# A sparse-attention block on eight cores: scale steps and low halves moved ahead, selected values copied ahead of the loop, weights loaded from ScalarE's queue

## The chip, the cores and the metric

One Trainium2 chip, all 8 cores, one sequence of the batch on each, nothing exchanged between them. The metric is the device time in microseconds of the slowest core.

## The reference

Two residual steps for `x` of shape (8, 1024, 256), cut to what is computed:

```python
b, s, _ = x.shape                       # x is layer-normed first
q = _rope(x @ Wq, HD)                   # 16 heads of 16
k = _rope(x @ Wk, HD)
v = x @ Wv
kb = k.reshape(b, nb, CB, -1) + pe      # blocks of 16 keys, 64 blocks
ck = einsum('bnkd,k->bnd', kb, wk_comp) # compressed keys; cv the same of v
sc = einsum(q4, ck4) * SCALE            # out_comp: softmax over whole past blocks
imp = sc.mean(axis=(1, 2))
_, top_idx = top_k(imp, 2)              # first 8 rows of each of two blocks
ss = einsum(q4, ks4) * SCALE            # out_sel: softmax over those 16 keys
sw = einsum(q4, k4) * SCALE             # out_win: softmax over the last 64 keys
g = softmax(xn @ Wg + bg)
out = g[...,0:1]*out_comp + g[...,1:2]*out_sel + g[...,2:3]*out_win
x = x + out @ Wo + bo
x = x + (layernorm(x) @ CB.T) * (SCB / 127) + bias
```

## The kernel before

Each core has 8 tiles of 128 rows (`T`). Every engine has one instruction stream, written by hand as a list of steps, and waits on counting semaphores. There is no scheduler: the order in the code is the order on the engine.

Products are taken exactly enough by splitting numbers in two float16 halves, a high and a low one. **`projections`** is the rope loop, one pass a tile. TensorE projects q and k of a tile (`project_qk`, L406). ScalarE copies them, scaled by 1/std (`keep_qk`). VectorE multiplies by the cosines (`rope_cos`), GpSimd by the sines (`sin_products`), and VectorE sums the two (`rope_add`, L1033) into `roped`. ScalarE writes the high halves (`high`), VectorE the low ones (`low`, L1038 and L1039, into `nat_q` and `nat_k`). TensorE turns the halves of the tile (`turn_halves`, eight transposes each for q and k, L432 and L438), sums the queries for the importance (L449) and adds the tile's part of the compressed keys (`compress_keys`, L457). VectorE and ScalarE copy the turned halves into `k_stack` and `q_stack`. Ahead of it are the means and their subtraction for a pair of tiles (`means`, L396, and `centre`) and the statistics of a pair. The halves need a scale, a power of two from bounds on the norms of all weights: ScalarE squares the weights in three parts (L815), TensorE sums them over the partitions (`sum_norms`, L423), and `find_scales` on VectorE is a chain of eight small steps, each behind the one before.

**`selection`** finds the two blocks, projects values and gates (`project_vg`, L417), gathers the selected keys (`gather_keys`) and values (`gather_values`, L569), computes the compressed values (`compress_values`) and begins with the scores by rows, of which only each row's maximum is kept: `row_window` and `row_cs` on TensorE, `reduce_window` (L1181) and `reduce_cs` on VectorE, `split_maxima` on GpSimd, `turn_maxima` (L625) on TensorE and `copy_maxima` on ScalarE. There are 16 groups (`GROUPS`), half of a tile's heads each.

**`attention`** runs over the groups: scores by columns on TensorE (`window_columns`, `cs_columns`), exponentials on ScalarE (L912, L913, L921, L922), low halves of the probabilities on VectorE (L1197) and GpSimd, the weighing of the values (`weigh_values`, L684 on), and the output projection and the feed-forward step of finished tiles. `keep_clock` (L748) is filler: matmuls whose result nobody reads, in passes 1 to 3 and after the last pass. In pass 0 VectorE and ScalarE split the compressed values in two halves (`compressed_values`), and ScalarE copies the selected values (`selected_values`).

All input transfers are issued by SP, in one order: the first pair of `x_t` (x transposed), `w_in` for q and k in two pieces, the first pair of `x_in`, the value part of `w_in`, tables, `w_cols`, `pe_sb`, then the other pairs and the late operands.

PSUM has eight banks; the means stand in bank 6, as do later the sums of the compressed values (`CV_BANK`).

## Time and profile before

| | |
|---|---|
| median of 3 runs | 182.57 us (182.24 to 184.54) |
| the profiled execution | 181.24 us |
| its span, slowest core (7) | 179.5 us, the eight cores 173.4 to 179.5 us |
| busy, TensorE / VectorE / ScalarE / GpSimd | 86% / 68% / 59% / 55% of the span |
| TensorE on the chain of work that ended last | 63% of the span |
| transfers | 7.12 MB, nearly all input in the first 20 us |

### The profile page before, as it was taken

What the parts mean: (1) busy time and instruction counts of PE and PEld (TensorE: products, weight loads), DVE (VectorE), ACT (ScalarE), POOL (GpSimd) and SP (SyncE); (2) the same over time, 40 slices, a digit from 0 to 9 for tenths busy, and PEclk for the clock granted to TensorE, in tenths of its full rate; (3) what the DMA queues carried; (4) which work ended last, traced back from release to release, by engine and by line L of the source; (5) the groups of instructions that cost most, each with busy time, mean ns of one, the idle gap of its engine ahead of it and who ended that gap; (6) DMA issues with size and microseconds to landing.
All of it is one profiled execution on the core that took longest, in us unless ns stands there. A gap on an engine that the chain in (4) does not pass through costs nothing.

```text
span 179.5 us, 5473 instructions; the slowest of 8 cores (173.4 to 179.5 us)
## 1 busy us (share of the span) xinstructions
PE 155.2 (86%) x2236; PEld 100.2 (56%) x2236; DVE 121.9 (68%) x282; ACT 105.4 (59%) x171; POOL 98.0 (55%) x185
## 2 busy tenths in 40 slices
PE   1798299878699996979899999999999999988794
PEld 1344266544476663435676656766666665666672
DVE  0259977887665756134787889899987863856631
ACT  3234527876664622255788777877888666688100
POOL 8867826863012733301345659577495943848722
PEclk9999979999999999657699999999999786999999
DMA  5999400000002200200200000001010000020000
GB/s 82 259 351 206 103 0 5 2 0 2 0 0 50 62 4 3 64 5 1 67 3 6 6 8 3 5 5 36 5 36 6 8 29 6 1 65 4 29 29 29
DMA packets 8038, 7.12 MB, mean 40 GB/s; under 512 B 3093, under 2 KB 6885, under 8 KB 8014
## 3 DMA queue, kind: packets, MB, share of 16 engines
q1 hardware_dynamic: 8014, 6.78, 14.7%
q8 instruction: 17, 0.28, 0.6%
q14 instruction: 7, 0.06, 0.1%
HBM read 4.49 MB, written 1.05 MB: 31 GB/s over the span
## 4 chain that ended last, share of the span: by engine, by line
PE 63%; DVE 10%; issue 8%; ACT 8%; POOL 5%; DMA 3%; SPq 0%; POOLq 0%; DVEq 0%; ACTq 0%
PE ps L684 7%; PE ps L406 6%; PE ps L721 5%; PE ps L731 4%; PE ps L417 3%; DMA w_in<-in_w_in 3%; PE ps L657 3%; PE ps L638 3%; PE ps L659 3%; POOL rope_s L1310 3%; PE ps L432 2%; PE ps L508 2%; PE ps L692 2%; PE ps L438 2%; PE ps L642 2%
## 5 line engine op out<-in xcount | busy, mean ns | idle before, releaser
L1359 POOL TENSOR_TENSOR cs_lo<-probs,cs_hi 128x512 f16<-128x512 f32 (+1 forms) x16 | 19.4, 1214 | 22.8 <-ACT probs L922 22.7
L1197 DVE TENSOR_TENSOR win_lo<-ps,win_hi 128x1024 f16<-128x1024 f32 x16 | 19.6, 1224 | 11.0 <-ACT ps L913 11.0
L912 ACT ACTIVATE win_hi<-ps,p_bias,score_scale 128x1024 f16<-128x1024 f32 x16 | 19.2, 1202 | 11.3 <-PE ps L642 6.9
L1181 DVE TENSOR_REDUCE neg_max<-ps 128x8 f32<-128x1024 f32 x16 | 19.5, 1217 | 6.1 <-PE ps L512 4.7
L1310 POOL TENSOR_TENSOR rope_s<-qk,tables 128x256 f32<-128x256 f32 x16 | 13.4, 858 | 10.4 <-ACT qk L788 10.4
L913 ACT ACTIVATE ps<-ps,p_bias,score_scale 128x1024 f32<-128x1024 f32 x16 | 18.7, 1168 | 0.0
L406 PE MATMUL ps<-w_in,x_t 128*128 128x512 f32 x32 | 17.4, 671 | 1.3 <-DMA w_in<-in_w_in 1.3
L1315 POOL TENSOR_TENSOR v_pair<-values,v_pair 128x256 f16<-128x256 f32 x8 | 5.3, 668 | 20.0 <-ACT gate L788 17.3
L684 PEld LDWEIGHTS ps<-v_half,win_hi 128*64 128x64 f16 x256 | 13.0, 113 | 4.0 <-issue 3.7
L684 PE MATMUL ps<-v_half,win_hi 128*64 128x17 f16 (+1 forms) x256 | 14.5, 179 | 0.8 <-issue 0.8
L684 PE MATMUL ps<-v_pair,win_hi 128*64 128x17 f16 (+1 forms) x256 | 14.5, 179 | 0.0
L684 PE MATMUL ps<-v_pair,win_lo 128*64 128x17 f16 x128 | 13.7, 178 | 0.0
L684 PE MATMUL ps<-v_half,win_lo 128*64 128x17 f16 x128 | 13.7, 178 | 0.0
L1190 DVE TENSOR_REDUCE neg_max<-ps 128x8 f32<-128x64 f32 (+7 forms) x16 | 7.2, 452 | 9.4 <-PE ps L547 5.9
L788 ACT ACTIVATE qk<-ps,rstd 128x512 f32<-128x512 f32 x8 | 5.5, 687 | 12.9 <-PE ps L406 11.6
L684 PEld LDWEIGHTS ps<-v_pair,win_hi 128*64 128x64 f16 x256 | 13.1, 113 | 0.0
L922 ACT ACTIVATE probs<-ps,p_bias,score_scale 128x512 f32<-128x512 f32 (+1 forms) x16 | 12.7, 796 | 0.0
L684 PEld LDWEIGHTS ps<-v_pair,win_lo 128*64 128x64 f16 x128 | 12.7, 114 | 0.0
L921 ACT ACTIVATE cs_hi<-ps,p_bias,score_scale 128x512 f16<-128x512 f32 (+1 forms) x16 | 12.7, 792 | 0.0
L684 PEld LDWEIGHTS ps<-v_half,win_lo 128*64 128x64 f16 x128 | 12.7, 114 | 0.0
L432 PE MATMUL ps<-halves,nat_q 128*128 128x128 f16 x64 | 5.1, 225 | 8.3 <-DVE nat_k L1039 8.3
L1347 POOL TENSOR_SCALAR neg_lim<-neg_max 128x24 f32<-128x24 f32 x16 | 4.7, 293 | 13.0 <-issue 6.3
(214 smaller groups left out, 458.5 us busy)
## 6 DMA issues: line engine op xcount, KB each, us to landing
x_t<-in_xt SPq DMA_DIRECT2D x4, 256.0 KB, 5.8
x_in<-in_x SPq DMA_DIRECT2D x4, 256.0 KB, 6.2
out<-values SPq DMA_DIRECT2D x8, 128.0 KB, 1.9
v_half<-v_pair SPq DMA_DIRECT2D x7, 136.0 KB, 2.4
w_in<-in_w_in SPq DMA_DIRECT2D x2, 256.0 KB, 5.1
w_out<-in_w_out SPq DMA_DIRECT2D x1, 512.0 KB
q_stack<-max_rows SPq DMA_DIRECT2D x32, 6.0 KB
rows_all<-in_rows SPq DMA_DIRECT2D x1, 385.5 KB
```

Source lines behind the costliest of these rows:

```text
L406: last = pe.matmul(ps[:, t % 2, :], x_t[:, c, tile_cols(t)], w_in[:, c, 0:2 * D], start=c == 0, stop=c == DC - 1)
L432: last = pe.transpose(halves_of(slice(0, P), QT_BANK, HP * P)[:, j * P:(j + 1) * P], nat_q[:, t % 2, 2 * j:2 * j + 2].rearrange("p h r -> ...
L684: pe.matmul(heads[g * WIN:(g + 1) * WIN, 2 * j + b, 0:width], p[:, s, b, at], v[:, t, h, part], start=j == 0 and b == 0 and n == 0, stop=F ...
L721: last = pe.matmul(ps[:, output_bank(t), 0:D], attn_t[:, t % 2, c, :], w_out[:, c, 0:D], start=c == 0, stop=c == DC - 1)
L912: act.activation(win_hi[:, i % 3], scores, ACT.Exp, bias=p_bias[:], scale=score_scale[:])
L913: act.activation(scores, scores, ACT.Exp, bias=p_bias[:], scale=score_scale[:]).then_inc(s_pw, 1)
L921: act.activation(cs_hi[:, i % 3, at], scores, ACT.Exp, bias=p_bias[:], scale=score_scale[:])
L922: act.activation(probs[:, i % 2, at], scores, ACT.Exp, bias=p_bias[:], scale=score_scale[:]).then_inc(s_pc, 1)
L1181: dve.tensor_reduce(neg_max[:, i, 0], row_window_banks(i).rearrange("p b (h k) -> p b h k", h=G), AX.X, ALU.max, negate=True).then_inc(s_r ...
L1197: dve.tensor_tensor(win_lo[:, i % 3], ps[:, WCOL_BANK:WCOL_BANK + 2, :], win_hi[:, i % 3], ALU.subtract).then_inc(s_lw, 1)
L1310: last = pool.tensor_tensor(by_head(rope_s[:, t % 2], 2 * H)[:, :, e::2], by_head(qk[:, t % 2], 2 * H)[:, :, 1 - e::2], s, ALU.mult)
L1359: pool.tensor_tensor(cs_lo[:, i % 3, at], probs[:, i % 2, at], cs_hi[:, i % 3, at], ALU.subtract).then_inc(s_lc, 1)
```

## The change

- SP no longer issues the weights and the two small operands. ScalarE's stream begins with them (`load_weights`): q/k weights in two pieces, `pe_sb`, `w_cols`, value weights.
- TensorE runs five matmuls of 128 columns on constants ahead of the first means and three behind (`raise_clock`). It projects tiles 0 and 1 in a row, then sums the norms. The parts of `pe` in the compressed keys and values are computed first in their accumulation and no longer last or in between, and the means get bank 3. Value tile 0 is projected in the last pass of the rope loop. In `selection` the turn of tile 7 goes ahead of the spread of the importance.
- VectorE: the first half of `find_scales` is a step of its own (`bound_scales`), which runs with `copy_norms` ahead of the first rope sum. `low(t - 1)` goes ahead of `rope_add(t)`, and `centre(2)` moves by a tile.
- GpSimd: the value block weights and the value deviations move one tile later; the maxima of group 1 are split ahead of the low halves of value tile 6.
- `compress_values(7)` and `gather_values` move from pass 0 of the loop to the end of `selection`, and so do `compressed_values` (VectorE, ScalarE) and `selected_values` (ScalarE), which stand ahead of the first exponentials. Pass 0 gets three filler matmuls behind a wait for the last selected value.

```diff
-        CK_BANK, QT_BANK, KT_BANK, MEAN_BANK, SMALL_BANK = 2, 4, 5, 6, 7
+        CK_BANK, QT_BANK, KT_BANK, MEAN_BANK, SMALL_BANK = 2, 4, 5, 3, 7
...
-            for c in range(DC):
-                sp.dma_start(w_in[:, c, 0:2 * D], w_in_d[c * P:(c + 1) * P, 0:2 * D]).then_inc(s_w_in, 16)
...
-            sp.dma_start(w_in[:, :, 2 * D:], w_in_d.rearrange("(c p) n -> p c n", p=P)[:, :, 2 * D:]).then_inc(s_wv_in, 16)
...
-            sp.dma_start(w_cols[:], cols_d).then_inc(s_small, 16)
-            sp.dma_start(pe_sb[:], pe_d).then_inc(s_small, 16)
...
             def compress_keys(t):
-                pe.wait_ge(s_rope, t + 1)
                 if t == 0:
...
-                last = pe.matmul(ps[0:NCS, CK_BANK, 0:D], block_wk[:, block_cols(t)], roped[:, t % 2, D:], start=t == 0, stop=False, skip_group_check=True)
-                if t == T - 1:
-                    last = pe.matmul(ps[0:NCS, CK_BANK, 0:D], pe_wk[:], pe_sb[:], start=False, stop=True, skip_group_check=True)
-                last.then_inc(s_ck, 1)
+                    pe.matmul(ps[0:NCS, CK_BANK, 0:D], pe_wk[:], pe_sb[:], start=True, stop=False, skip_group_check=True)
+                pe.wait_ge(s_rope, t + 1)
+                pe.matmul(ps[0:NCS, CK_BANK, 0:D], block_wk[:, block_cols(t)], roped[:, t % 2, D:], start=False, stop=t == T - 1,
+                          skip_group_check=True).then_inc(s_ck, 1)
+            def start_values():
+                pe.wait_ge(s_bwv, 6)
+                pe.matmul(ps[:, CV_BANK, 0:D], pe_wv[:].rearrange("p b n -> p (b n)"), pe_sb[:], start=True, stop=False, skip_group_check=True)
+                pe.matmul(ps[:, CV_BANK, D:], pe_wx[:], pe_sb[:], start=False, stop=False, skip_group_check=True)
...
             def compress_values(t):
...
-                if t == 0:
-                    pe.wait_ge(s_bwv, 6)
...
-                    last = pe.matmul(ps[:, CV_BANK, 0:D], block_wv[:, t * P:(t + 1) * P], values[:, t], start=t == 0, stop=False, skip_group_check=True)
+                    last = pe.matmul(ps[:, CV_BANK, 0:D], block_wv[:, t * P:(t + 1) * P], values[:, t], start=False, stop=False, skip_group_check=True)
...
-                if t == 0:
-                    last = pe.matmul(ps[:, CV_BANK, 0:D], pe_wv[:].rearrange("p b n -> p (b n)"), pe_sb[:], start=False, stop=False, skip_group_check=True)
-                    last = pe.matmul(ps[:, CV_BANK, D:], pe_wx[:], pe_sb[:], start=False, stop=False, skip_group_check=True)
...
+            def raise_clock(n):
+                for _ in range(n):
+                    pe.matmul(ps[:, 1, 0:P], over_d[:], ones[:], start=True, stop=True)
             def projections():
+                pe.wait_ge(s_const, 1)
+                raise_clock(5)
...
-                for t in range(T + 1):
+                raise_clock(3)
+                project_qk(0)
+                project_qk(1)
+                sum_norms()
+                means(1)
+                for t in range(2, T + 1):
...
-                    if t == 0:
-                        sum_norms()
-                        means(1)
-                    if t >= 2:
-                        turn_halves(t - 2)
-                        sum_queries(t - 2)
-                    if t in (1, 3):
-                        means((t + 3) // 2)
-                    if t:
-                        compress_keys(t - 1)
+                    else:
+                        project_vg(0)
+                        start_values()
+                    if t == 2:
+                        compress_keys(0)
+                        means(2)
+                    turn_halves(t - 2)
+                    sum_queries(t - 2)
+                    if t == 3:
+                        means(3)
+                    compress_keys(t - 1)
...
             def row_window(i):
...
             def selection():
-                project_vg(0)
+                project_vg(1)
...
-                project_vg(1)
+                turn_halves(T - 1)
...
-                turn_halves(T - 1)
...
+                compress_values(7)
+                gather_values()
...
             def mean_of_ffn_weights():
...
                     if k:
...
-                    if k == 0:
-                        compress_values(7)
-                        gather_values()
-                    elif k < 4:
+                    if 0 < k < 4:
...
                     if k + 2 < GROUPS:
...
                     if k + W_EARLY < GROUPS:
...
+                    if k == 0:
+                        pe.wait_ge(s_csv, 7)
+                        keep_clock(MISC_BANK, 3)
...
                     if k + 1 < GROUPS:
...
             def scaled(o, i, scale):
...
+            def load_weights():
+                for c in range(DC):
+                    act.dma_start(w_in[:, c, 0:2 * D], w_in_d[c * P:(c + 1) * P, 0:2 * D]).then_inc(s_w_in, 16)
+                act.dma_start(pe_sb[:], pe_d).then_inc(s_small, 16)
+                act.dma_start(w_cols[:], cols_d).then_inc(s_small, 16)
+                act.dma_start(w_in[:, :, 2 * D:], w_in_d.rearrange("(c p) n -> p c n", p=P)[:, :, 2 * D:]).then_inc(s_wv_in, 16)
             def keep_qk(t):
...
+                if t == 1:
+                    act.wait_ge(s_norm_w, 1)
...
                 keep_values(6)
                 copy_maxima(1)
                 keep_values(7)
+                compressed_values()
+                selected_values()
             def copy_maxima(i):
                 act.wait_ge(s_mt_ps, i + 1)
...
                     if k == 0:
                         act.wait_ge(s_gsub, 3)
                         act.activation(gate[:], gate[:], ACT.Exp).then_inc(s_gexp, 1)
-                        compressed_values()
-                        selected_values()
+            load_weights()
             act.wait_ge(s_const, 1)
             act.activation(den[:, 0, 0:1], p_bias[:], ACT.Exp)
             projections()
...
-            def find_scales():
+            def bound_scales():
...
                 dve.scalar_tensor_tensor(bound[:], bound[:], 4.0 * 2.0 ** -53 / RANGE ** 2, bound_cs[:], ALU.mult, ALU.mult).then_inc(s_scale, 1)
+            def find_scales():
...
                 for t in range(T):
                     rope_cos(t)
                     if t == 0:
+                        copy_norms()
+                        bound_scales()
                         centre(1)
+                    if t == 2:
+                        centre(2)
                     if t >= 2:
                         stack_k(t - 2)
+                    if t >= 1:
+                        low(t - 1)
                     rope_add(t)
                     if t == 0:
-                        copy_norms()
                         find_scales()
                         pair_statistics(1)
-                    if t >= 1:
-                        low(t - 1)
-                    if t == 1:
-                        centre(2)
                     if t == 2:
                         pair_statistics(2)
                     if t == 3:
...
                 reduce_window(5)
                 reduce_cs(2)
                 reduce_window(6)
+                compressed_values()
                 gate_logits()
             def reduce_window(i):
...
                     if k:
                         combine(k - 1)
                     if k == 0:
-                        compressed_values()
                         gates()
                     if k + W_EARLY < GROUPS:
                         reduce_window(k + W_EARLY)
...
             block_weights()
             for t in range(T):
                 sin_products(t)
-                if t == 0:
+                if t == 1:
                     value_block_weights()
-                if t == 1:
                     deviations(1)
+                if t == 2:
                     value_deviations(0)
                     value_deviations(1)
-                if t == 2:
                     value_ones()
                 if t == 3:
                     deviations(2)
...
             values_low(4)
             split_maxima(0)
             values_low(5)
+            split_maxima(1)
             values_low(6)
-            split_maxima(1)
             values_low(7)
             for k in range(GROUPS + 1):
                 if k:
```

TensorE at the start of the program (`over_d` and `ones` are constants), before:

```order
L396 MATMUL ps<-x_t,over_d 128x256 x2
L406 MATMUL ps<-w_in,x_t 128x512 x2
L423 MATMUL ps<-norm_sq,ones 128x8
L396 MATMUL ps<-x_t,over_d 128x256 x2
L406 MATMUL ps<-w_in,x_t 128x512 x2
L396 MATMUL ps<-x_t,over_d 128x256 x2
L457 MATMUL ps<-roped,block_wk 80x256
L406 MATMUL ps<-w_in,x_t 128x512 x2
L432 MATMUL ps<-halves,nat_q 128x128 x8
```

and now:

```order
L473 MATMUL ps<-ones,over_d 128x128 x5
L391 MATMUL ps<-x_t,over_d 128x256 x2
L473 MATMUL ps<-ones,over_d 128x128 x3
L401 MATMUL ps<-w_in,x_t 128x512 x4
L418 MATMUL ps<-norm_sq,ones 128x8
L391 MATMUL ps<-x_t,over_d 128x256 x2
L401 MATMUL ps<-w_in,x_t 128x512 x2
L451 MATMUL ps<-pe_sb,pe_wk 80x256
L453 MATMUL ps<-roped,block_wk 80x256
L391 MATMUL ps<-x_t,over_d 128x256 x2
L427 MATMUL ps<-halves,nat_q 128x128 x8
L433 MATMUL ps<-halves,nat_k 128x128 x8
```

The eight short matmuls are new, both projections stand in a row, and the first turn (`halves<-nat_q`) has the means of pair 2 and the third projection ahead of it.

VectorE from the cosine product of tile 1 (`ps<-ps,rstd,tables`) on, before:

```order
L1025 SCALAR_TENSOR_TENSOR ps<-ps,rstd,tables 128x512
L1033 TENSOR_TENSOR roped<-ps,rope_s 128x512
L1038 SCALAR_TENSOR_TENSOR nat_q<-roped,scales,nat_q 128x16x16
L1039 SCALAR_TENSOR_TENSOR nat_k<-roped,scales,nat_k 128x16x16
L977 TENSOR_TENSOR x_t<-x_t,ps 128x2x256
L1025 SCALAR_TENSOR_TENSOR ps<-ps,rstd,tables 128x512
L1043 COPY k_stack<-ps 128x8x128
L1033 TENSOR_TENSOR roped<-ps,rope_s 128x512
L1038 SCALAR_TENSOR_TENSOR nat_q<-roped,scales,nat_q 128x16x16
```

and now, where the low halves (`nat_q`, `nat_k`) have gone ahead of the rope sum (`roped`):

```order
L1045 SCALAR_TENSOR_TENSOR ps<-ps,rstd,tables 128x512
L1058 SCALAR_TENSOR_TENSOR nat_q<-roped,scales,nat_q 128x16x16
L1059 SCALAR_TENSOR_TENSOR nat_k<-roped,scales,nat_k 128x16x16
L1053 TENSOR_TENSOR roped<-ps,rope_s 128x512
L1045 SCALAR_TENSOR_TENSOR ps<-ps,rstd,tables 128x512
L995 TENSOR_TENSOR x_t<-x_t,ps 128x2x256
L1063 COPY k_stack<-ps 128x8x128
L1058 SCALAR_TENSOR_TENSOR nat_q<-roped,scales,nat_q 128x16x16
L1059 SCALAR_TENSOR_TENSOR nat_k<-roped,scales,nat_k 128x16x16
L1053 TENSOR_TENSOR roped<-ps,rope_s 128x512
```

ScalarE from the gate of the last value tile to the second group's exponentials, before:

```order
L788 ACTIVATE gate<-ps,rstd 128x3
L912 ACTIVATE win_hi<-ps,p_bias,score_scale 128x1024
L913 ACTIVATE ps<-ps,p_bias,score_scale 128x1024
L785 ACTIVATE max_rows<-ps 48x128
L921 ACTIVATE cs_hi<-ps,p_bias,score_scale 128x512
L922 ACTIVATE probs<-ps,p_bias,score_scale 128x512
L952 ACTIVATE gate<-gate 128x24
L785 ACTIVATE cs_parts<-ps 64x8x16 x2
L785 ACTIVATE x_parts<-x_values 128x2x8x16
L785 ACTIVATE cs_parts<-ps 16x16x16 x2
L912 ACTIVATE win_hi<-ps,p_bias,score_scale 128x1024
```

and now:

```order
L796 ACTIVATE gate<-ps,rstd 128x3
L793 ACTIVATE cs_parts<-ps 64x8x16 x2
L793 ACTIVATE x_parts<-x_values 128x2x8x16
L793 ACTIVATE cs_parts<-ps 16x16x16 x2
L931 ACTIVATE win_hi<-ps,p_bias,score_scale 128x1024
L932 ACTIVATE ps<-ps,p_bias,score_scale 128x1024
L793 ACTIVATE max_rows<-ps 48x128
L940 ACTIVATE cs_hi<-ps,p_bias,score_scale 128x512
L941 ACTIVATE probs<-ps,p_bias,score_scale 128x512
L971 ACTIVATE gate<-gate 128x24
L931 ACTIVATE win_hi<-ps,p_bias,score_scale 128x1024
```

The copies into `cs_parts` and `x_parts` stand ahead of the first group's exponentials and no longer ahead of the second's.

## Rows read from the trace of the kernel before

**Rows 1.** Cores view: span and mean granted clock of one core, median of a die

```profile
core 7: 179.5 us, clock 0.933
die 0 (median of its cores): 177.4 us, clock 0.950
```

**Rows 2.** Chain of waits of core 7: start us, us, what

```profile
1.72 5.42 DMA w_in<-in_w_in
...
135.95 1.13 PE ps L721 x4
...
140.94 2.01 PE ps L731 x4
...
147.77 2.02 PE ps L721 x4
...
154.77 1.13 PE ps L731 x4
```

**Rows 3.** TensorE in time, 0 to 40 us: start, us, instructions, idle before

```profile
7.27 3.75 PE L406 MATMUL ps<-w_in,x_t 128*128 128x512 f32 x4 [1.28 <-DMA w_in<-in_w_in]
...
12.31 1.88 PE L406 MATMUL ps<-w_in,x_t 128*128 128x512 f32 x4
...
21.29 0.82 PE L432 MATMUL ps<-halves,nat_q 128*128 128x128 f16 x8 [4.09 <-DVE nat_k L1039]
...
24.04 2.36 PE L406 MATMUL ps<-w_in,x_t 128*128 128x512 f32 x4
```

**Rows 4.** Windows: busy us (instructions) by engine, granted clock, transfers' share, GB/s

```profile
0.00:5.00 5.00, 1.08 (x3) 0.90 (x4) 0.43 (x6) 1.49 (x2) 4.47 (x14) 1.00 0.53 98
5.00:10.00 5.00, 3.72 (x7) 1.44 (x5) 1.96 (x6) 2.02 (x6) 3.51 (x7) 1.00 0.97 280
...
20.00:25.00 5.00, 3.71 (x22) 2.91 (x23) 4.50 (x9) 2.28 (x4) 3.33 (x5) 0.66 0.06 7
...
75.00:80.00 5.00, 3.59 (x44) 1.84 (x37) 1.68 (x4) 1.51 (x2) 0.73 (x3) 0.50 0.26 59
```

**Rows 5.** Group of the page for the turns of the query halves

```profile
L432 PE MATMUL ps<-halves,nat_q 128*128 128x128 f16 x64 | 5.1, 225 | 8.3 <-DVE nat_k L1039 8.3
```

**Rows 6.** TensorE in time, 40 to 96 us

```profile
46.59 0.62 PE L432 MATMUL ps<-halves,nat_q 128*128 128x128 f16 x8 [2.52 <-DVE nat_k L1039]
...
49.80 0.38 PE L449 MATMUL ps<-nat_q,ones_h 128*80 128x256 f16 x2
...
57.26 1.14 PE L417 MATMUL ps<-w_in,x_t 128*128 128x259 f32 x4
...
71.74 0.24 PE L625 MATMUL ps<-halves,neg_parts 128*48 128x128 f16 x1 [1.49 <-POOL neg_parts L1352]
```

**Rows 7.** ScalarE in time, third of the weights squared

```profile
9.32 0.63 ACT L815 ACTIVATE qk<-w_in 128x512 f32<-128x512 f32 x1 [0.76 <-DMA w_in<-in_w_in]
```

**Rows 8.** Transfers: KB of each, median us to landing

```profile
w_in<-in_w_in SPq DMA_DIRECT2D x2, 256.0 KB, 5.1
...
w_in<-in_w_in SPq DMA_DIRECT2D x1, 259.0 KB, 6.6
```

**Rows 9.** VectorE in time, start

```profile
14.19 0.15 DVE L998 TENSOR_SCALAR norm_all<-ps 128x8 f32<-128x8 f32 x1
...
19.15 0.69 DVE L1033 TENSOR_TENSOR roped<-ps,rope_s 128x512 f32<-128x512 f32 x1
```

**Rows 10.** TensorE of core 4, its first turn of halves

```profile
20.89 0.62 PE L432 MATMUL ps<-halves,nat_q 128*128 128x128 f16 x8 [1.12 <-DVE nat_k L1039]
```

**Rows 11.** GpSimd in time, low halves of value tile 6

```profile
70.05 0.67 POOL L1315 TENSOR_TENSOR v_pair<-values,v_pair 128x256 f16<-128x256 f32 x1 [4.42 <-ACT gate L788]
```

**Rows 12.** VectorE in time, the reduction of window 6

```profile
76.04 1.22 DVE L1181 TENSOR_REDUCE neg_max<-ps 128x8 f32<-128x1024 f32 x1 [1.78 <-PE ps L512]
```

**Rows 13.** ScalarE in time, second group's exponentials

```profile
86.81 1.20 ACT L912 ACTIVATE win_hi<-ps,p_bias,score_scale 128x1024 f16<-128x1024 f32 x1
```

**Rows 14.** TensorE in time, the turn of group 3's maxima

```profile
89.72 0.28 PE L625 MATMUL ps<-halves,neg_parts 128*48 128x128 f16 x1
```

## The prediction

> **What bounds the kernel now.** I read the cores first: the time is that of the slowest core, and the profiled core 7 spans 179.5 us against 177.4 us in the middle of its neighbours, at a lower granted clock [rows 1]. Part of core 7's span is its own. The chain of waits, read next, shows where: from 135.95 to 140.94 us one pass of the attention loop takes 5.0 us, the next two take 6.8 and 7.0 us with the same instructions [rows 2]; that is two passes at half clock, 3.8 us that the edit neither causes nor cures.
>
> Then the page's groups and the windows. The loop from 92 us on is a stream of TensorE work with hardly a gap, and its order after the first pass is unchanged. So what the change can win lies ahead of 90 us, in four places. (a) The start: core 7 waits 5.42 us for the q/k weights [rows 2], and projects tile 0 in 3.75 us where tile 1 takes 1.88 us [rows 3], the same four passes at the two clock levels. (b) TensorE waits 4.09 us before the first turn of halves, for `nat_k` of tile 0, and finds the clock at half behind it, 0.66 in the stretch [rows 3, 4]. (c) All turns of halves together wait 8.3 us for `nat_k` [rows 5], so 4.2 us fall in the rest of the rope loop, the last of them 2.52 us [rows 6]. (d) Between 70 and 90 us: a wait of 1.49 us for the second group's maxima, then 0.50 of clock from 75 to 80 us [rows 4, 6], and half clock once more behind 86 us. This last stretch is the largest loss.
>
> **Start, weights from ACT's queue.** Before, SP issues the first `x_t` pair, both q/k weight pieces, `x_in`, the v weights, tables and the small operands in a row. Now ACT issues five of these transfers beside SP, while ACT has nothing else to do until the weights are there. The transfers are busy with bytes, not with issuing: share 0.97 at 280 GB/s from 5 to 10 us [rows 4]. ACT squares the last third of the weights at 9.32 us, just when they land [rows 7]; it keeps q and k of tile 0 only behind that. If the two queues share the transfers half and half, 788 KB of SP's stand beside the 788 KB of weights when the v weights end (from 256.0, 256.0 and 259.0 KB a piece [rows 8]), 1576 KB against some 1283 KB before: at 280 to 350 GB/s about 1 us later than 9.3 us. The warm-up (eight short matmuls ahead of and behind the means) fills the wait from 1.2 us, so tile 0 should be projected in 1.9 us instead of 3.75 us; but ACT then waits for the v weights, so this 1.9 us is hidden. I count the start at nothing on tile 0: 1.9 us at most if the v weights land no later, a loss of 1 us if they do and nothing hides it.
>
> The trace shows one load queue alone, so it can't tell whether two of them move more; only 0.53 of the transfers' time is used from 0 to 5 us, at 98 GB/s [rows 4], so there is room, and that is the first rival below. The Trainium skill (DMA: Bandwidth & Descriptors, section Issuing engines are not separate DMA queues) states that DMAs of all issuers interleave on the same 16 engines and that a second issuer only saves the issue time. By that rule the sum below stands and the first rival is out; no run of this case has two issuers yet.
>
> **Scale steps and low halves moved ahead.** VectorE's row from the end of the first rope sum: copy of the norms at 14.19 us, the bounds to 14.97 us, then the remaining steps, the statistics of the next pair, the cosine product and at 19.15 us the rope sum of tile 1 (0.69 us), and only then the low halves, whose end frees TensorE at 21.29 us [rows 3, 9]. Now the first 0.78 us of it stand ahead of the first rope sum, in a place where VectorE has 0.4 us of wait, and the low halves stand ahead of the second rope sum: 0.6 us (its pitch in the row) gone. Together 1.4 us: the first turn near 19.9 us. Later by up to 1 us if the v weights are; for that and for the 0.4 us of the moved steps that is not hidden I keep 0 to 1.4 us as bounds and take 1.4, because the second projection (unhindered by sum_norms and means) brings ACT's second copy forward by some 2 us, and the sine product with it.
> TensorE, which now does the third projection later and the means of pair 2 just ahead of the turn, has a gap of 1 to 2 us where it had 4.09. Core 4 had a gap of 1.12 us at this place and stayed at full clock, its turn taking 0.62 us against core 7's 0.82 us [rows 10, 3]. So the clock stays: turn 0 to the end of projection 3 runs from 21.29 to 26.40 us [rows 3], 5.1 us, and the same work takes 3.4 us at full clock in the next tile. 1.7 us, 0 if the clock falls anyway. **Start in all: 3.1 us** (bounds -1 to 5).
>
> **Rope loop.** Low halves ahead of the rope sum bring each turn 0.6 us forward, but put the sum, which the projection two tiles on waits for, 0.8 us back. Of the 4.2 us of waiting [rows 5, 3] the last 2.52 us is the clearest: low halves of tile 6 wait for a rope sum of tile 7 which itself waits for GpSimd; without it they could start about 1.1 us earlier. Bounds 0 and 4.2 us; I take **2.0 us**, near the middle, since VectorE works nearly without a hole here and can't give everything back. What was nearly late, and is next: VectorE itself.
>
> **Selection.** Two matmuls of `pe` against the value weights, about 1 us, leave the path and run where TensorE would wait for tile 6; the turn of tile 7 (0.9 us) moves under the importance sums. VectorE's stacking of tile 7 then limits the first window rows. From the end of the last query sum (49.80 + 0.38 us) to the value projection behind the key gather (57.26 us) [rows 6]: 7.1 us becomes about 5.9. **1.2 us** (0 to 2).
>
> **Maxima of group 1.** GpSimd took the low halves of tile 6 first and stood 4.42 us idle for them until 70.05 us [rows 11], while the maxima that it had to split next were there at some 68.3 us. Now they go first (0.9 us), ready ahead of TensorE's arrival at 71.74 - 1.49 = 70.25 us. The wait of **1.5 us** goes [rows 6]; the low halves of tile 6 then start when ACT has them, as before.
> With that gap closed I expect no fall behind it, and the work from 71.74 us to the end of the reduction at 77.26 us [rows 6, 12] runs at full speed: 4.3 us of matmuls become some 2.6, **1.7 us**; 0 if it falls anyway.
>
> **Start of the loop.** Values of tile 7 and the gather of selected values now run while VectorE reduces the last window, instead of between the first and second group. The price: on ACT five copies and a wait for VectorE stand ahead of the first exponentials. Count from the end of that reduction (77.26 us before): products 0.4, ACT's copies 0.9, VectorE's difference 0.45, ACT's selected copies 0.83, so the first exponentials start at +2.7 us where they started at +1.2. But group 2's maxima are no longer behind the gather: exponentials 2.25, copy 0.2, the next pair 1.4, exp 0.15, and the second group's start at +6.9 us instead of 86.81 - 77.26 = 9.55 [rows 12, 13]. TensorE's third turn of maxima stood at 89.72 us [rows 14], +12.5 us, behind 1.9 us of filler and 1.6 us of weighing at half clock; I get +10.3. **2.2 us** (bounds -1 and 3.5). The new filler (three matmuls, 1.2 us at full clock) lies in a wait for VectorE and costs nothing; the wait ahead of it holds up nobody who isn't waiting for ACT too.
>
> **Sum.** 3.1 + 2.0 + 1.2 + 1.5 + 1.7 + 2.2 = 11.7 us. The profiled execution took 181.24 us (span 179.5), so 169.5 us; it lies 1.3 us under the median of 182.57 us, so the forecast is 170.9 us.
>
> **Rivals.**
> Two queues move more. If the idle half of the transfers' first 5 us is used, the v weights land by 8.3 us instead of 10.3, ACT keeps tile 0 as soon as it is projected, and everything behind it comes 2 us earlier: 168.9 us. Chance 0.08.
> The clock falls at the loop's start. In the new order TensorE has two holes there: about 0.6 us ahead of the filler and 2.1 us after it, until VectorE has the first low window. For it: before, the hole of 1.49 us was followed by a fall [rows 6, 4]. Against: the second hole comes behind a stretch at full work. A fall costs the 1.7 us again and some 0.3 more: 172.9 us. Chance 0.22.
> The first transfers come later: 1.3 us on the q/k weights (256 KB more ahead of them at 200 GB/s) and 1 us on `x_t`, so that warm-up and means are apart and the clock isn't won: 2.3 us, 173.2 us. Chance 0.09.
> VectorE is the bound of the rope loop: low halves first, and the sum's lateness eats all; with a share of the loop start gone, 4 us less than my sum: 174.9 us. Chance 0.11.
> The change hardly does what it says: every wait removed shows up as the next one, and only the maxima wait (1.5 us) and part of a clock stretch stay: 179.5 us. Chance 0.06.
> Slower: the clock falls inside the loop. Passes 4 to 15 have no filler. Core 7 shows the price, 1.9 us a pass [rows 2], in two passes. If the new phase between engines at the loop's entrance kept small holes open in every pass, twelve passes would cost 23 us; above six passes at half clock more than core 7 has now (11.7 / 1.9) it turns the sign, and with ten it stands near 190 us. Against it: all passes but two run at their 5.0 us on this core [rows 2]. Chance 0.04.
>
> **Chances and range.** Forecast 0.40. Under 2% (3.7 us, about what a measurement of this kernel can tell from no change) are the fifth rival and 0.02 of the fourth's tail: 0.08. Faster by more: 0.88. Slower: 0.04. The range goes from 166 us (every upper bound half used, 5 us more) to 178 us, which takes in the first four rivals with the random two passes of core 7.
>
> **What would show it.** First turn of halves near 20 us with a gap of 2 us or less and clock 1.00 from 20 to 25 us; tile 0 projected in 1.9 us; the last query sum near 45 us; no wait of TensorE for `neg_parts` of group 1; clock 1.00 where 0.50 stood from 75 to 80 us; ACT's second exponentials some 7 us behind the end of the seventh window reduction. I am wrong if the clock row shows a new fall behind the filler, or if the waits for `nat_k` in the rope loop come back as waits for the rope sum.

## The result and the profile after

| | before | after |
|---|---|---|
| median of the runs, us | 182.70 (182.24 to 184.54, 4 runs) | 176.84 (176.25 to 180.09, 4 runs) |
| profiled execution, us | 181.24 | 177.26 |
| its slowest core's span, us | 179.5 (core 7) | 175.5 (core 3) |

The ratio after to before is 0.9645, 95% interval 0.9556 to 0.9735: faster by 5.9 us of the 11.8 us forecast. The range held it; half of the gain is missing. The two profiled executions differ by 4.0 us only, since that of before lies 1.5 us under its median.

The cores view of after comes first. Seven of eight cores are alike, and core 6, which alone kept its clock at the start, is 6.3 us ahead of core 3.

```profile
core 3: 175.5 us, clock 0.951
...
core 6: 169.2 us, clock 0.980
```

**The start.** The chain of waits of core 3, 0 to 30 us (start us, us, what), against [rows 2]:

```profile
2.84 11.48 DMA w_in<-in_w_in
...
15.06 0.58 ACT qk L796
...
16.62 0.77 DVE bound L1022
...
18.77 0.61 DVE roped L1053
...
19.52 3.75 PE ps L401 x4
```

The wait is now for the value weights, not for those of q and k. ScalarE squares their third as soon as they land, in time of that engine (start, us, instruction, idle before):

```profile
14.34 0.63 ACT L832 ACTIVATE qk<-w_in 128x512 f32<-128x512 f32 x1 [4.69 <-DMA w_in<-in_w_in]
```

That is 9.32 us in [rows 7]. Over the eight cores it was 9.3 to 10.0 us (median 9.8) before and is 12.1 to 14.3 us (median 12.8) after. The first means, too, start at 4.7 to 6.8 us where they stood at 3.5 to 3.9. The transfers of after (KB of each, median us from issue to landing) and its queues (packets, MB, share), against [rows 8]:

```profile
q1 hardware_dynamic: 7278, 5.98, 12.5%
q10 hardware_dynamic: 736, 0.81, 1.9%
...
w_in<-in_w_in ACTq DMA_DIRECT2D x1, 259.0 KB, 11.5
```

TensorE of core 3 from 0 to 60 us, against [rows 3, 6]:

```profile
1.31 2.50 PE L473 MATMUL ps<-ones,over_d 128*128 128x128 f32 x10 [1.31 <-DVE ones_h L990]
...
6.80 2.08 PE L391 MATMUL ps<-x_t,over_d 128*128 128x256 f32 x4 [3.00 <-DMA x_t<-in_xt]
...
9.95 4.44 PE L401 MATMUL ps<-w_in,x_t 128*128 128x512 f32 x8
...
19.52 3.75 PE L401 MATMUL ps<-w_in,x_t 128*128 128x512 f32 x4 [2.99 <-DVE roped L1053]
...
26.91 1.06 PE L427 MATMUL ps<-halves,nat_q 128*128 128x128 f16 x8
...
42.44 0.62 PE L427 MATMUL ps<-halves,nat_q 128*128 128x128 f16 x8 [0.49 <-DVE nat_k L1059]
...
51.95 0.41 PE L444 MATMUL ps<-nat_q,ones_h 128*80 128x256 f16 x2
```

The warm-up runs, and the first two projections take 4.44 us for eight passes, nearly full clock. Then TensorE has no work until the rope sum of tile 0. Both projections stood in a row, so nothing is left for this hole of 2.99 us. The third projection finds the clock at half, 3.75 us. The first turn of halves starts at 26.91 us (median of the cores 25.4) against 21.29 us (median 21.4), at the half level. From there the kernel catches up: the 8.3 us of waits for `nat_k` [rows 5] have shrunk to one of 0.49 us, and the last query sum is at 51.95 us on this core, 50.55 in the median against 49.9 before.

Windows of core 3 (length, busy us of PE, PEld, DVE, ACT, POOL with the number of instructions, granted clock, transfers' share, GB/s), against [rows 4]:

```profile
0.00:5.00 5.00, 2.50 (x10) 2.21 (x10) 0.43 (x6) 1.38 (x2) 4.47 (x14) 1.00 0.46 123
5.00:10.00 5.00, 3.19 (x11) 2.84 (x12) 1.05 (x3) 1.44 (x5) 3.48 (x6) 1.00 1.00 252
10.00:15.00 5.00, 4.39 (x9) 1.57 (x8) 1.22 (x7) 0.66 (x3) 1.49 (x3) 1.00 1.01 288
15.00:20.00 5.00, 1.81 (x7) 1.40 (x8) 4.10 (x10) 1.22 (x3) 4.28 (x7) 0.85 0.86 229
20.00:25.00 5.00, 5.00 (x8) 1.58 (x7) 4.63 (x15) 2.82 (x5) 2.23 (x5) 0.50 0.04 6
...
75.00:80.00 5.00, 4.58 (x66) 2.73 (x62) 2.38 (x8) 3.33 (x7) 0.36 (x2) 1.00 0.20 45
80.00:85.00 5.00, 2.91 (x67) 1.92 (x68) 3.78 (x8) 4.55 (x7) 1.15 (x1) 0.83 0.25 57
85.00:90.00 5.00, 5.00 (x73) 3.41 (x69) 2.99 (x7) 1.62 (x4) 1.42 (x4) 0.50 0.02 5
```

The clock is 1.00 where 0.50 stood from 75 to 80 us, as forecast, and 0.50 ten microseconds later. TensorE of core 3 there:

```profile
78.47 1.56 PE L756 MATMUL ps<-w_out,x_t 128*128 128x256 f32 x6 [0.42 <-ACT cs_parts L793]
...
82.12 0.41 PE L646 MATMUL ps<-q_stack,k_stack 54*128 54x64 f16 x16 [2.09 <-DVE win_lo L1219]
```

The turns of the maxima of groups 1 and 3 on core 7, the core of [rows 6, 14]:

```profile
69.08 0.24 PE L633 MATMUL ps<-halves,neg_parts 128*48 128x128 f16 x1
...
85.98 0.30 PE L633 MATMUL ps<-halves,neg_parts 128*48 128x128 f16 x1
```

The wait of 1.49 us for `neg_parts` is gone, here and on every core. In its place, behind the new filler, stands one of 2.09 us for VectorE's first low window, and the clock falls behind it on all eight cores.

### The profile page after: what moved, and what is told of

Same layout as the page of the kernel before. It is cut to its first block, busy times and chain, and to the rows that moved or that the text cites. A ratio compares the mean times of both kernels' runs of the same rounds, so it can differ in the third digit from the quotient of the medians.

```text
span 175.5 us, 5515 instructions; the slowest of 8 cores (169.2 to 175.5 us)
## 1 busy us (share of the span) xinstructions
PE 156.5 (89%) x2258; PEld 103.5 (59%) x2258; DVE 122.1 (70%) x282; ACT 105.5 (60%) x171; POOL 98.4 (56%) x185
## 4 chain that ended last, share of the span: by engine, by line
PE 64%; DVE 10%; ACT 8%; DMA 7%; issue 6%; POOL 2%; ACTq 1%; POOLq 0%; DVEq 0%
PE ps L692 7%; DMA w_in<-in_w_in 7%; PE ps L401 6%; PE ps L729 4%; PE ps L739 3%; PE ps L412 3%; PE ps L646 3%; PE ps L515 3%; PE ps L665 3%; PE ps L667 2%; PE ps L519 2%; PE ps L700 2%; PE ps L427 2%; PE ps L453 2%; PE ps L433 2%
## 5 line engine op out<-in xcount | busy, mean ns | idle before, releaser
L692 PEld LDWEIGHTS ps<-v_half,win_hi 128*64 128x64 f16 x256 | 13.3, 115 | 3.3 <-issue 3.0
L692 PEld LDWEIGHTS ps<-v_pair,win_hi 128*64 128x64 f16 x256 | 13.3, 115 | 0.0
L1336 POOL TENSOR_TENSOR v_pair<-values,v_pair 128x256 f16<-128x256 f32 x8 | 5.3, 667 | 13.3 <-ACT gate L796 13.3
L941 ACT ACTIVATE probs<-ps,p_bias,score_scale 128x512 f32<-128x512 f32 (+1 forms) x16 | 12.8, 797 | 0.0
L401 PEld LDWEIGHTS ps<-w_in,x_t 128*128 128x128 f32 x32 | 6.8, 220 | 9.2 <-issue 5.4
L739 PE MATMUL ps<-w_out,x_t 128*128 128x256 f32 x32 | 9.0, 405 | 1.9 <-ACT x_t L793 1.9
L729 PE MATMUL ps<-w_out,attn_t 128*128 128x256 f32 x32 | 9.0, 405 | 1.6 <-ACT attn_t L793 1.6
```

What stands on the lines that cost most here:

```text
L401: last = pe.matmul(ps[:, t % 2, :], x_t[:, c, tile_cols(t)], w_in[:, c, 0:2 * D], start=c == 0, stop=c == DC - 1)
L692: pe.matmul(heads[g * WIN:(g + 1) * WIN, 2 * j + b, 0:width], p[:, s, b, at], v[:, t, h, part], start=j == 0 and b == 0 and n == 0, stop=F ...
L729: last = pe.matmul(ps[:, output_bank(t), 0:D], attn_t[:, t % 2, c, :], w_out[:, c, 0:D], start=c == 0, stop=c == DC - 1)
L739: last = pe.matmul(ps[:, output_bank(t), 0:D], x1_t[:, t % 2, c, :], w_out[:, c, D:], start=c == 0, stop=c == DC - 1)
L941: act.activation(probs[:, i % 2, at], scores, ACT.Exp, bias=p_bias[:], scale=score_scale[:]).then_inc(s_pc, 1)
```

## Experiments

The kernel before gave 182.85 us in the runs beside e1 to e4 (181.61 to 183.54), 183.14 beside e5 to e8 (179.96 to 184.74) and 182.59 beside e9 to e12 (179.93 to 183.72), seven runs each. Times are medians.

### Which queue loads the weights, and does the warm-up help?

**e1_weights_on_sp**, run again as **e12_weights_on_sp_again**: after with the five transfers back in SP's row, in the order of before.

```diff
             load_xt(0)
+            for c in range(DC):
+                sp.dma_start(w_in[:, c, 0:2 * D], w_in_d[c * P:(c + 1) * P, 0:2 * D]).then_inc(s_w_in, 16)
             load_x(0)
+            sp.dma_start(w_in[:, :, 2 * D:], ...).then_inc(s_wv_in, 16)
             sp.dma_start(tables[:], consts["tables"]).then_inc(s_tables, 16)
+            sp.dma_start(w_cols[:], cols_d).then_inc(s_small, 16)
+            sp.dma_start(pe_sb[:], pe_d).then_inc(s_small, 16)
...
-            load_weights()
```

> The changed kernel, with the five weight and operand transfers back in SP's stream in the order of before. Theory A (the second queue costs the start: in the changed kernel the v weights land near 13 to 14 us instead of 9.4, the first x_t pair at 5 to 6.8 us instead of 3.6): v weights again near 9.4 us, first turn of halves near 20 us instead of 25 to 27, time near 172 us. Rival B (the rope loop is bound by VectorE and gives the lateness back): first turn earlier all the same, but the last query sum within 1.5 us of the changed kernel's 52 us, time 175.5 to 177 us.

Measured: 195.19 us (174.73 to 197.36, 5 runs). In four of the five executions between two and six cores had a mean clock of 0.77 to 0.81 and spans of 185 to 196 us, while the others ended at 167 to 173 us; so the median tells nothing of the queue. The fifth, 174.73 us, is the profiled one: value weights at 8.9 to 10.1 us, first turn at 21.5 to 24.4, last query sum at 45.7 to 49.4. The clock still fell at the start (0.50 to 0.70 from 15 to 20 us).

> The first experiment once more: the changed kernel with all weights in SP's stream, warm-up kept, filler of three. Its time swung between 174.7 and 197 us, with some cores at a mean clock near 0.78. If this belongs to the kernel, half of the executions again show cores at 0.76 to 0.82 and 190 us and more; if it was the chip at that time, all lie within 173.5 to 176 us.

Measured: 176.20 us (174.45 to 191.55, 4 runs); one execution had cores at 0.80 to 0.82, the other three took 174.45 to 177.24 us. So the low clock comes back in this kernel, but not in most of its executions. Without the cores at low clock, the queue is worth some 2 us with the warm-up in place; the ranges overlap (174.45 to 177.24 against 176.25 to 180.09), so this is weaker than what e2 shows.

**e2_qk_only_on_act**: only the q/k weights stay with ScalarE.

```diff
             load_x(0)
+            sp.dma_start(w_in[:, :, 2 * D:], ...).then_inc(s_wv_in, 16)
             sp.dma_start(tables[:], consts["tables"]).then_inc(s_tables, 16)
+            sp.dma_start(w_cols[:], cols_d).then_inc(s_small, 16)
+            sp.dma_start(pe_sb[:], pe_d).then_inc(s_small, 16)
...
-                act.dma_start(pe_sb[:], pe_d).then_inc(s_small, 16)
-                act.dma_start(w_cols[:], cols_d).then_inc(s_small, 16)
-                act.dma_start(w_in[:, :, 2 * D:], ...).then_inc(s_wv_in, 16)
```

> The changed kernel, with only the q/k weights on ScalarE's queue; v weights on SP behind the first x_in, then tables and small operands. Theory A, if what hurts is that ScalarE's later transfers share with SP's bulk: v weights near 10.5 us, first turn near 22 us, time near 173.5 us. If it is the x_t pair that is delayed by sharing: no better than the changed kernel, 176 to 177 us. Rival B: 176 us whatever lands when.

Measured: 174.36 us (173.84 to 175.06), ratio 0.9556 (0.9497 to 0.9615). Value weights at 8.5 to 9.8 us, first turn at 20.4 to 23.0, last query sum at 44.6 to 48.5. With the warm-up in place, the late value weights are worth 2.5 us of time (176.84 to 174.36). The clock still falls at the start on seven of eight cores.

**e3_before_queue_only**: before, with nothing but the five transfers on ScalarE's queue.

```diff
             load_xt(0)
-            for c in range(DC):
-                sp.dma_start(w_in[:, c, 0:2 * D], ...).then_inc(s_w_in, 16)
             load_x(0)
-            sp.dma_start(w_in[:, :, 2 * D:], ...).then_inc(s_wv_in, 16)
...
+            load_weights()
             act.wait_ge(s_const, 1)
```

> The kernel before, with only the move of the five transfers to ScalarE's queue. Theory A: 3 to 5 us slower than before, 186 us, v weights near 13 us. Rival B: within 1.5 us of before, 182 to 184 us.

Measured: 185.54 us (182.64 to 210.12, 6 runs; the longest had two cores at 0.75 to 0.78), ratio 1.0138 (1.0033 to 1.0243). Value weights at 11.6 to 13.3 us, last query sum at 48.5 to 52.9. The delay of the value weights belongs to the queue alone, whatever else is edited. Five of the six runs are longer than every run of before beside them, so this part of the change is by itself a loss; its size, 0.3 to 2.4% by the interval, isn't settled. In the profiled execution, which is the shortest, the last query sum is at 49.8 us in the median, as before: where the others lose their time, no trace shows.

**e4_no_warm_up**: after without the warm-up.

```diff
                 pe.wait_ge(s_const, 1)
-                raise_clock(5)
                 means(0)
-                raise_clock(3)
                 project_qk(0)
```

> The changed kernel without the eight warm-up matmuls. Theory A: the first projections wait for transfers and v weights anyway, and ran at half clock even with them (3.75 us and more a tile): same time within 1 us, 176 to 178 us. Rival C (the warm-up is worth its 1.9 us): 2 us slower, 179 us.

Measured: 175.47 us (174.99 to 175.75, 4 runs), ratio 0.9591 (0.9524 to 0.9658); no run as slow as the fastest of after. TensorE of core 3:

```profile
9.71 6.68 PE L401 MATMUL ps<-w_in,x_t 128*128 128x512 f32 x8 [0.78 <-DVE x_t L993]
...
18.95 1.96 PE L401 MATMUL ps<-w_in,x_t 128*128 128x512 f32 x4 [1.47 <-DVE roped L1051]
...
22.79 0.62 PE L427 MATMUL ps<-halves,nat_q 128*128 128x128 f16 x8
```

Now the first two projections take 6.68 us instead of 4.44, and this costs nothing, for they lie inside the wait for the value weights. The hole behind them is 1.47 us instead of 2.99 (1.47 to 2.34 us on seven cores, which stay at 1.00 from 15 to 30 us; 2.92 us on core 2, which falls), and the third projection takes 1.96 us instead of 3.75. A part of the shorter hole is a collision that core 3 escapes here; it is told below. The warm-up won the clock where nobody waited for TensorE and lost it where everybody did.

**e5_qk_on_act_no_warm_up**: e2 and e4 together; the base of e6, e7, e8 and e11.

> The changed kernel with only the q/k weights on ScalarE's queue and without the eight warm-up matmuls. Theory A2 (two losses at the start: sharing delays the v weights, and the warm-up lets the clock rise early and then fall in the gap ahead of the third projection): both go, clock 1.00 from 15 to 30 us on most cores, first turn near 20.5 us, time near 172.5 us. Rival (only the v weights' landing counts): as the kernel with the weights moved and the warm-up kept, 174.4 us.

Measured: 173.83 us (171.82 to 174.35, 4 runs). That is 0.5 us under e2, with overlapping ranges: once the value weights come early, what the warm-up costs in time can't be told, though its fall of the clock is gone. Clock 1.00 from 10 to 30 us on all cores, first turn at 20.3 to 22.4 us, last query sum at 44.5 to 46.6. The start is now about what the prediction wanted. The hole of 2.09 us ahead of the second group's windows is there on every core; the clock falls behind it on five, the slowest, core 4, among them:

```profile
75.96 0.54 PE L647 MATMUL ps<-q_stack,k_stack 54*128 54x64 f16 x16 [2.09 <-DVE win_lo L1217]
```

### What is lost at the entrance of the loop?

**e6_filler_8**: e5 with a longer filler in pass 0.

```diff
                         pe.wait_ge(s_csv, 7)
-                        keep_clock(MISC_BANK, 3)
+                        keep_clock(MISC_BANK, 8)
```

> The kernel without warm-up and with v weights on SP, and eight filler matmuls instead of three in the first pass of the loop, which fill the hole of 2.1 us ahead of the second group's windows. Theory D (the fall of the clock at 84 us comes from that hole and cost the 2.2 us that the loop's start was to give): clock 1.00 from 80 to 90 us, time 2 us below the same kernel with three, near 170.5 us. Rival: the clock falls all the same or ScalarE is the bound there, within 0.5 us of it.

Measured: 170.18 us (169.72 to 171.50, 4 runs), 0.929 of the kernel before by the medians. TensorE of core 5, its slowest, and the windows of the same core:

```profile
73.73 3.72 PE L757 MATMUL ps<-w_out,x_t 128*128 128x256 f32 x16 [0.42 <-ACT cs_parts L794]
77.39 0.41 PE L647 MATMUL ps<-q_stack,k_stack 54*128 54x64 f16 x16
```

```profile
75.00:80.00 5.00, 5.00 (x94) 3.70 (x93) 3.52 (x7) 4.55 (x7) 1.15 (x1) 1.00 0.21 47
80.00:85.00 5.00, 4.86 (x115) 3.26 (x114) 4.31 (x10) 3.61 (x6) 2.87 (x7) 1.00 0.07 17
```

In the place of the hole of 2.09 us stand ten more matmuls, of 0.23 us each, and behind them the clock is 1.00. It is so on all eight cores from 5 to 90 us. Against e5 that gives back 3.65 us. Seven of the eight cores end at 165.1 to 167.4 us. The hole itself costs nothing: the three cores of e5 that have it and keep their clock end at 165.8 to 167.5 us. What costs is the fall.

**e7_copies_in_loop**: e5 with the gather of selected values, the last compressed values and their copies where they stood before, in pass 0, and no filler there.

```diff
                 row_window(6)
-                compress_values(7)
-                gather_values()
                 window_columns(0)
...
                     output_first(k)
-                    if 0 < k < 4:
+                    if k == 0:
+                        compress_values(7)
+                        gather_values()
+                    elif k < 4:
                         keep_clock(MISC_BANK, DC)
...
                 keep_values(7)
-                compressed_values()
-                selected_values()
```

> The kernel without warm-up and with v weights on SP, with the gather, the last compressed values and the copies back in the first pass of the loop, as before, and no filler in that pass. If the move is worth what the sum gave it (2.2 us): 174.7 us. If the fall of the clock behind it ate all: 172.5 us, the same.

Measured: 173.14 us (172.26 to 174.31, 5 runs), not to be told from e5. On six cores the clock falls. On cores 2 and 6 it stays at 1.00 from 5 us to the end of the loop, and so they show the old order at full clock. The turns of the maxima of groups 1 and 6 on core 2 of e7, then on core 0 of e6:

```profile
64.51 0.24 PE L632 MATMUL ps<-halves,neg_parts 128*48 128x128 f16 x1
...
93.03 0.24 PE L632 MATMUL ps<-halves,neg_parts 128*48 128x128 f16 x1 [0.16 <-POOL neg_parts L1369]
```

```profile
64.28 0.24 PE L634 MATMUL ps<-halves,neg_parts 128*48 128x128 f16 x1
...
93.24 0.24 PE L634 MATMUL ps<-halves,neg_parts 128*48 128x128 f16 x1 [0.18 <-POOL neg_parts L1371]
```

The stretch takes 28.52 and 28.53 us on these two cores of e7 and 28.93 to 28.97 us on the eight cores of e6. At full clock the move of the copies wins nothing and costs 0.4 us. The 3.0 us between the times of e6 and e7 are the clock, which stays on all eight cores of e6 and on two of e7; the two end at 165.6 and 165.3 us, like those of e6. The old order with a filler of its own wasn't tried, so whether it would keep its clock on all cores isn't known.

**e11_maxima_behind**: e6 with the maxima of group 1 behind the low halves of value tile 6, as before.

```diff
             values_low(5)
-            split_maxima(1)
             values_low(6)
+            split_maxima(1)
```

> q/k weights on ScalarE's queue, no warm-up, filler of eight; the maxima of group 1 are split behind the low halves of value tile 6, as before. My sum's terms: the wait of 1.5 us comes back, 171.7 us, and if the clock falls behind it another 1.5 to 2 us, 173.5 us, with clock 0.50 in some window from 65 to 75 us. Rival (something else is late next): 170.2 to 170.8 us.

Measured: 172.29 us (171.92 to 173.94, 4 runs), ratio 0.9523 (0.9412 to 0.9634); by the medians of all runs it is 0.944 of the kernel before, where e6 is 0.929. TensorE of core 7 and its windows:

```profile
66.10 0.24 PE L634 MATMUL ps<-halves,neg_parts 128*48 128x128 f16 x1 [1.49 <-POOL neg_parts L1371]
```

```profile
65.00:70.00 5.00, 3.90 (x31) 2.19 (x31) 1.37 (x3) 1.26 (x4) 2.06 (x8) 0.77 0.13 30
70.00:75.00 5.00, 5.00 (x49) 2.48 (x52) 3.02 (x8) 2.66 (x6) 0.15 (x1) 0.55 0.13 31
```

The 1.49 us is back to the hundredth, and the clock falls behind it on six of eight cores. One line in the order of GpSimd is worth 2.1 us.

### Is the order of the rope loop worth its term?

**e8_low_after_add**: e5 with the low halves behind the rope sum again.

```diff
-                    if t >= 1:
-                        low(t - 1)
                     rope_add(t)
...
                         pair_statistics(1)
+                    if t >= 1:
+                        low(t - 1)
```

> The kernel without warm-up and with v weights on SP, with the low halves behind the rope sum, as before. My term of 2.0 us for the rope loop and 0.6 of the start: 175 us, TensorE again waiting 4 us and more for the low halves in the rope loop. Rival (VectorE is full and gives it back): 172.5 to 173.5 us.

Measured: 176.70 us (175.48 to 177.34, 4 runs), 2.9 us over e5. TensorE of core 0:

```profile
23.50 0.62 PE L430 MATMUL ps<-halves,nat_q 128*128 128x128 f16 x8 [1.46 <-DVE nat_k L1057]
...
39.11 0.62 PE L430 MATMUL ps<-halves,nat_q 128*128 128x128 f16 x8 [0.54 <-DVE nat_k L1057]
```

The waits for `nat_k` are back, 1.2 to 1.5 us at the first turn and smaller ones at later tiles, and the last query sum is at 47.1 to 49.3 us, against 44.5 to 46.6 (medians 47.8 and 45.3). The five cores whose clock stays at 1.00 end at 168.0 to 169.6 us, the three such cores of e5 at 165.8 to 167.5, so 2 us and more of the difference is order and not clock.

### The queue once more, with the clock kept

**e9_all_on_act_filler_8** is e4 with the filler of eight, all five transfers on ScalarE's queue. **e10_all_on_sp_filler_8** is the same with all of them on SP's. With e6 these are three placings of one kernel.

> The changed kernel's transfers (all weights on ScalarE's queue), without warm-up, with eight filler matmuls at the loop's start. Against the same kernel with v weights on SP (170.2 us, first turn at 19.5 to 22.3 us) it shows the price of the late v weights alone, without the clock: v weights near 12.2 us, first turn 1 to 1.5 us later, time 171.3 to 171.9 us. Rival (the clock was the whole price): 170.2 us.

Measured: 174.26 us (174.11 to 174.81, 4 runs), ratio 0.9596 (0.9472 to 0.9719). Cores view, then TensorE of core 1:

```profile
core 1: 172.1 us, clock 0.970
...
core 3: 165.6 us, clock 1.000
```

```profile
18.35 2.71 PE L401 MATMUL ps<-w_in,x_t 128*128 128x512 f32 x4 [2.98 <-DVE roped L1051]
...
24.70 1.06 PE L427 MATMUL ps<-halves,nat_q 128*128 128x128 f16 x8
```

Six cores end at 165.6 to 167.5 us, as fast as in e6; their hole ahead of the third projection is 1.47 to 2.42 us. On cores 1 and 4 it is 2.98 us, and their clocks fall. Core 1 (0.50 from 20 to 25 us) sets the time, and core 4 ends second, at 168.1 us. I had added the delay to every core, and it showed in two: what the late weights cost the kernel is the fall behind that hole, 4.1 us against e6.

> The same again with all weights in SP's stream as before. If a second queue brings nothing for the start (the transfers are full either way): v weights near 9.6 us, x_t pair at 4 us, same 170.2 us within 0.7. If the q/k weights' own queue is a gain: 171 to 172 us.

Measured: 172.04 us (168.85, 170.97, 173.11 and 173.51), ratio 0.9506 (0.9377 to 0.9635). Value weights at 8.6 to 9.7 us, first turn at 19.0 to 20.6, last query sum at 43.2 to 44.7, the earliest of all kernels; spans of the profiled execution 164.1 to 167.1 us. It isn't told apart from e6 (169.72 to 171.50): a second queue for the q/k weights brings nothing that can be measured, and one for all of them costs 2 to 4 us.

## Why half of the gain came

**Right: the hand-walked order.** The last query sum was forecast 5.1 us earlier (3.1 + 2.0): e6 has it at 44.7 us in the median against 49.9, 5.2 us earlier. The rope loop's 2.0 us, with the 0.6 us of the low halves at the start, is borne out by e8 (the last query sum 2.6 us later in the median, 2.9 us on the time; the waits for `nat_k` return). The forecast for the stretch from that sum to the turn of group 1's maxima was 2.7 us (1.2 + 1.5); core 7 took 21.94 us before and 19.44 after (49.64 to 69.08), 2.5 us less. The wait for `neg_parts` went, and e11 brings it back. ScalarE's exponentials stand 2.85 and 7.2 us behind the end of the seventh window reduction (75.59 us), forecast 2.7 and 6.9.

**Wrong: "Start, weights from ACT's queue".** I shared the two queues half and half and got 1 us, hidden. It was 3.0 us at the value weights, on the chain and hidden by nothing. When they landed on core 3, at 14.3 us, some 3.1 MB had moved, of which 0.81 MB were ScalarE's queue's whole load (the rows of its queues and windows above: 123, 252 and 288 GB/s over 5, 5 and 4.3 us): a quarter, not a half. By the order of issue, the value weights now compete with all that SP had issued meanwhile, the second pair of tiles and the tables among it, of which the old order kept them clear. e3 shows the delay alone, and e2 takes it away for 2.5 us. Rival 3 (2.3 us) had the first transfers late and the clock not won. It named the q/k weights and `x_t`, not the value weights, and on core 3 the warm-up did win the clock, only to lose it in the next hole: a near price for another mechanism. The rule of the Trainium skill (DMA: Bandwidth & Descriptors, section Issuing engines are not separate DMA queues) that a second issuer saves only the time of issuing agrees with e10 against e6, 172.04 and 170.18 us in overlapping runs, and rival 1 (two queues move more) falls: by 10 us both kernels have moved 1.9 MB (123 and 252 GB/s here, 98 and 280 before [rows 4]).

**Wrong: "so the clock stays".** I compared the new gap ahead of the first turn with core 4's 1.12 us [rows 10], and did not see that two projections in a row move the hole to between the second and the third, where it is 2.98 or 2.99 us on seven cores. From the median of 21.4 us the moved steps promise 20.0; 3.0 us for the weights and 1.9 us for a projection at half clock make it 24.9; it was at 25.4. The warm-up was counted as hidden; with the late weights it costs 1.4 us (e4).

**Wrong: the price of "the first 0.78 us of it" (Scale steps and low halves).** I took the moved steps at their old durations, 0.28 and 0.22 us for L1004 and L1007, and as nearly hidden. In the new place GpSimd's sine products run beside them. VectorE and GpSimd of core 3 of after, in time:

```profile
15.72 3.23 POOL L1331 TENSOR_TENSOR rope_s<-qk,tables 128x256 f32<-128x256 f32 x4 [3.19 <-ACT qk L796]
...
16.62 0.77 DVE L1022 TENSOR_SCALAR bound<-norm_all 128x3 f32<-128x3 f32 x1
17.30 0.15 DVE L1023 TENSOR_SCALAR bound_cs<-norm_all 128x3 f32<-128x3 f32 x1
17.49 0.68 DVE L1025 SCALAR_TENSOR_TENSOR bound<-bound,bound_cs 128x3 f32<-128x3 f32 x1
```

And in e6, core 5, where GpSimd is done with the first pair of products at 15.66 us and starts the next at 16.72:

```profile
16.28 0.23 DVE L1020 TENSOR_SCALAR bound<-norm_all 128x3 f32<-128x3 f32 x1
...
16.61 0.16 DVE L1023 SCALAR_TENSOR_TENSOR bound<-bound,bound_cs 128x3 f32<-128x3 f32 x1
16.72 1.63 POOL L1329 TENSOR_TENSOR rope_s<-qk,tables 128x256 f32<-128x256 f32 x2 [1.06 <-ACT qk L797]
```

The two slow steps end within 0.06 us of the ends of GpSimd's second and third product (0.81 us each from 15.72: 17.34 and 18.15), as if each had waited for one. The Trainium skill (SBUF — State Buffer, section SBUF: two separate sides) says that VectorE, in an instruction with two SBUF inputs or in a 2-port perf mode, and GpSimd, in one that reads SBUF, exclude each other for the whole instruction; the rows agree that one waits for the other, with 1.45 us for the two steps against 0.39. Which steps are caught, the number of operands alone doesn't tell. L1022 reads a block and a column of `norm_all`, L1025 two tiles, and L1023 between them, with 0.15 us, reads one. But the kernel before has the same collision at a later step of the chain, which reads one operand as well (VectorE of core 7):

```profile
15.91 0.76 DVE L1015 TENSOR_SCALAR scales<-bound 128x3 f32<-128x3 f32 x1
```

It takes 0.69 to 0.81 us beside GpSimd's second pair of products on seven cores of before, and 0.17 us on core 4, where these products start only later. So the price stood in the trace that I predicted from, at the steps that stayed and not at those that moved. The moved steps now stand ahead of the rope sum that TensorE waits for. On core 6 they take 0.40 and 0.79 us and the hole is 1.91 us; on the seven others 0.77 and 0.68 (0.69 on one), and it is 2.98 or 2.99. In the profiles of the eight kernels without warm-up, the two take 0.23 to 0.33 and 0.16 us on thirty-six of the 64 cores, and there, and on no other core, the hole is 1.47 us. In e1 and e12 the first of them takes 2.5 to 3.0 us on eleven cores, beside three or four products in a row, and the hole is 3.5 to 4.1 us. So this collision is a part of the hole that takes the clock. That is read from the traces; no run moved these two steps alone.

**Wrong: "Start of the loop, 2.2 us", and with it part of "Maxima of group 1, 1.7 us".** From group 1's turn to group 3's, core 7 went from 17.98 to 16.90 us (85.98 - 69.08), 1.1 of the 3.9 us forecast. In e6 the same stretch of the same core is 14.79 us, 3.2 us less. What stood between was rival 2: the clock falls behind the hole of 2.09 us, which that rival named with its length and put at 0.22, because TensorE was busy ahead of it. It fell on all eight cores. The price given to it was 2.0 us; the stretch lost 2.8 (3.9 - 1.1), and the kernel wins 3.65 us by filling the hole (e5 to e6).

But the term had a second fault, which no rival named. It compared +6.9 us for the second group's exponentials with the 9.55 us of before, and the new times with rows that ran at 0.50 of the clock [rows 4]. On core 2 of e7, with the old order at full clock, these exponentials start 7.4 us behind the end of the seventh window reduction (76.09 against 68.70), and core 5 of e6 has 7.2. The 2.2 us were the price of the lost clock, not of the order: at full clock the move of the copies costs 0.4 us (e7), and with the clock kept on all cores the 1.7 us and the 2.2 us come back together, 3.2 us of the 3.9 (e6).

So rival 2 came true and something near rival 3 with it, where each had been priced alone. Forecast 170.9, plus 2.0 and 2.3, is 175.2 us; that this lies near 176.84 is in part luck, since rival 3 had another cause and the term of 2.2 us another source. The runs give the sum in steps: 2.5 us for the value weights (e2), 0.5 us for the warm-up (e5, within the spread) and 3.65 us for the hole at the loop's entrance (e6) lead from 176.84 to 170.18 us, 0.7 under the forecast. In another order the shares differ: the warm-up costs 1.4 us while the weights are late (e4), and the late weights 4.1 us once the entrance is filled (e9 against e6). They work through the same clock, so they don't add up independently.

Rival 6 (the clock falls inside the loop, near 190 us) did not come in after. The low clock of e1 and e12 has its size, 185 to 196 us, without its mechanism: it was there in some executions of one program and not in the others.

## What to carry to other kernels

When an edit closes one wait, walk the order once more for the next hole on TensorE as long as those that took the clock here (1.49 us and more), and fill it or price a clock fall there. Before a gain is read off the old rows, look at their granted clock: rows at 0.50 make a new order look better than it is. A warm-up belongs just ahead of work that others wait for; ahead of work that itself waits, it buys nothing and can cost. Transfers on a second queue lose their place in the first one's order: keep there only what the first would otherwise be late in issuing, and see what of the old queue now goes beside it. A short step moved from one place to another is priced by what runs on the engines beside it there.
